# Edge records of a graph kernel: which order is scattered, which is placed by products, and when relation rows are gathered

### Which function is being tuned?

```python
N_NODES, D, E, R = 3125, 256, 53125, 500       # src, dst: (E,), edge_type: (E,)
x = LN(x + L0(x))      # one-head attention, summed by src: out[src] += att * h[dst]
x = LN(x + L1(x))      # three convolutions:  agg[dst] += xw[src] * norm
x = LN(x + L2(x))      # three four-head attentions with self loops, summed by dst
x = LN(x + L3(x))      # relation layer, summed by dst:
#   gate = sigmoid(rel[type] @ gate_w + gate_b)
#   m    = clifford_linear(h[src] * rel[type]) * gate * norm ;  agg[dst] += m
```

### Which lines change?

The order by dst is ranked first and its records, now with the edge type, are scattered. The order by src is ranked second and placed by products: only one value is placed, the dst node less 1562 and never zero, so each column needs one value row and not two. The gate stands between the two rankings, with its inputs loaded ahead and on a semaphore of their own. The ring of relation rows has its own buffer (it shared `early`). Of the 440 relation tiles, 120 are gathered in the front, as soon as the dst records are loaded: 60 are stored by the ScalarE queue ahead of all its later steps, 60 by the SyncE queue ahead of the low rows of the edge keys.

```diff
-REL_GAP = {1: (0, 65), 2: (65, 105), 3: (105, 145), 4: (145, 220)}
-REL_SPREAD = {1: (220, 290), 2: (290, 360), 3: (360, T)}
+REL_EARLY = 60
+REL_FRONT = 120
+REL_GAP = {4: (170, 220), 5: (280, 310), 6: (370, 390)}
+REL_SPREAD = {0: (120, 170), 1: (220, 280), 2: (310, 370), 3: (390, T)}
+ORDERS = ("dst", "src")
+MIDDLE = N // 2
...
-        RST = early[:, 0:RS * (D + 1)].rearrange("p (q d) -> p q d", d=D + 1)
+        RST = sb("RST", [P, RS, D + 1])
...
+        def relation_stores(eng, first, last):
+            for t in range(first, last):
+                q = t % RS
+                eng.wait_ge(rel_got[q], 16 * (t // RS + 1))
+                eng.dma_start(rel_rows[t, :, :], RST[:, q, :]).then_inc(rel_put[q], 16)
...  # SyncE
             for s_, turns in zip(s_sorted, STAGE_TURNS):
                 sp.wait_ge(s_, 16 * SC_U * turns)
+            sp.dma_start(rec["dst"][:, 0:T * 4], records.rearrange("(p t) f -> p (t f)", p=P)).then_inc(s_rec, 16)
             sp.wait_ge(s_rused, 1 + 2 * SC_TURNS)
             sp.dma_start(X3[:, 0:B - 1, :], x[0:(B - 1) * P, :].rearrange("(b p) d -> p b d", p=P)).then_inc(s_loadx, 16)
-            sp.dma_start(rec["src"][:, 0:T * 4], records.rearrange("(p t) f -> p (t f)", p=P)).then_inc(s_rec, 16)
...
+            relation_stores(sp, REL_EARLY, REL_FRONT)
             for n, o in enumerate(("src", "dst")):
                 sp.wait_ge(s_low, n + 1)
                 sp.dma_start(low_rows[o].rearrange("(c t) e -> t c e", t=CH),
...  # GpSimd
             pool.wait_ge(s_rec, 16)
+            pool.wait_ge(s_relst, 16)
+            relation_gathers(0, REL_FRONT)
...
-                if heads == H:
+                if kind == "attend":
                     relation_gathers(*REL_SPREAD[before(n, "attend")])
...  # TensorE, place
                     for k in range(VC):
-                        for part in range(2):
-                            ins = nc.tensor.matmul(ps[:, 1 + part, 0:T], V_lane[g][0:EP, k, part, :], V_tile[g][0:EP, k, :],
-                                                   start=first and k == 0, stop=last and k == VC - 1)
+                        ins = nc.tensor.matmul(ps[:, 1, 0:T], V_lane[g][0:EP, k, :], V_tile[g][0:EP, k, :],
+                                               start=first and k == 0, stop=last and k == VC - 1)
...  # ScalarE
+            relation_stores(act, 0, REL_EARLY)
             n_self = roots = n_zero = n_square = 0
             for step in PLAN:
...
-                    for t in range(*REL_SPREAD.get(l, (0, 0))):
-                        q = t % RS
-                        act.wait_ge(rel_got[q], 16 * (t // RS + 1))
-                        act.dma_start(rel_rows[t, :, :], RST[:, q, :]).then_inc(rel_put[q], 16)
+                    relation_stores(act, *REL_SPREAD[l])
...  # VectorE, place
-                L(v.tensor_scalar(a, S_typ, 15, None, ALU.bitwise_and))
-                L(v.tensor_scalar(b, S_src, P - 1, None, ALU.bitwise_and))
-                v.tensor_copy(S_q, a)
-                L(v.tensor_copy(S_f, b))
-                L(v.scalar_tensor_tensor(lo, S_q, float(P), S_f, ALU.mult, ALU.add))
-                L(v.tensor_scalar(a, S_typ, 4, None, ALU.logical_shift_right))
-                L(v.tensor_scalar(b, S_src, 7, None, ALU.logical_shift_right))
-                v.tensor_copy(S_q, a)
-                L(v.tensor_scalar(S_f, b, 1024.0, None, ALU.add))
-                L(v.scalar_tensor_tensor(hi, S_q, 32.0, S_f, ALU.mult, ALU.add))
+                L(v.tensor_copy(S_f, S_dst))
+                L(v.tensor_scalar(S_q, S_f, float(MIDDLE), None, ALU.is_ge))
+                L(v.scalar_tensor_tensor(value, S_f, -float(MIDDLE), S_q, ALU.add, ALU.add))
...
-                    v.tensor_scalar(V_tile[g][0:EP, k, :], V_iota[0:EP, :], V_st[st][:, 2, col:col + 1], None, ALU.is_equal)
-                    v.tensor_scalar(V_lane[g][0:EP, k, 0, :], V_iota[0:EP, 0:P], V_st[st][:, 3, col:col + 1],
-                                    V_st[st][:, 0, col:col + 1], ALU.is_equal, ALU.mult)
-                    return v.tensor_scalar(V_lane[g][0:EP, k, 1, :], V_iota[0:EP, 0:P], V_st[st][:, 3, col:col + 1],
-                                           V_st[st][:, 1, col:col + 1], ALU.is_equal, ALU.mult)
+                    v.tensor_scalar(V_tile[g][0:EP, k, :], V_iota[0:EP, :], V_st[st][:, 1, col:col + 1], None, ALU.is_equal)
+                    return v.tensor_scalar(V_lane[g][0:EP, k, :], V_iota[0:EP, 0:P], V_st[st][:, 2, col:col + 1],
+                                           V_st[st][:, 0, col:col + 1], ALU.is_equal, ALU.mult)
...  # the unpacking after the products: 16 operations become 4
...
-            rank(0, "src")
-            rank(1, "dst")
+            rank(0, "dst")
+            gate()
+            rank(1, "src")
             place()
```

More of the change, by code:

```diff
@@ L145, in gnn_program @@
         rel_rows = nc.dram_tensor("relation_rows", (T, P, D + 1), F32).ap()
-        records = nc.dram_tensor("records_src", (P * T, 4), I32).ap()
+        records = nc.dram_tensor("records_dst", (P * T, 4), I32).ap()
         X = sb("X", [P, B * D])
@@ L282, in gnn_program @@
         assert R_at + 9000 <= 2 * B * D
-        V4 = A[0:EP, 9 * EC:13 * EC].rearrange("p (f c) -> p f c", f=4)
-        V_st = [HY[0:EP, n * 4 * SC_U:(n + 1) * 4 * SC_U].rearrange("p (f c) -> p f c", f=4) for n in range(2)]
+        V4 = A[0:EP, 9 * EC:12 * EC].rearrange("p (f c) -> p f c", f=3)
+        V_st = [HY[0:EP, n * 3 * SC_U:(n + 1) * 3 * SC_U].rearrange("p (f c) -> p f c", f=3) for n in range(2)]
         V_at = 8 * SC_U + 24
@@ L289, in gnn_program @@
                   for n in range(2)]
-        V_lane = [HY[:, 5000 + n * VC * P:5000 + (n + 1) * VC * P].bitcast(F16).rearrange("p (c s n) -> p c s n", s=2, n=P)
+        V_lane = [HY[:, 5000 + n * VC * P:5000 + n * VC * P + VC * P // 2].bitcast(F16).rearrange("p (c n) -> p c n", n=P)
                   for n in range(2)]
@@ L296, in gnn_program @@
         V_s = HY[:, 0:T]
-        V_n = [HY[:, n * T:(n + 1) * T].bitcast(I32) for n in range(1, 6)]
         V_x = [HY[:, n * T:(n + 1) * T] for n in range(6, 10)]
@@ L330, in gnn_program @@
         s_sorted = [sem(f"sorted{k}") for k in range(2)]
-        s_rec, s_placed = sem("records_loaded"), sem("dst_records_placed")
+        s_rec, s_placed = sem("dst_records_loaded"), sem("src_records_placed")
         s_vst, s_vhot, s_vps, s_vsum, s_vsum_ps = (sem(n) for n in (
@@ L336, in gnn_program @@
         s_ohc = sem("bf16_rows_ready")
+        s_gatein = sem("gate_inputs_loaded")
         s_rhot, s_rturn, s_rcopy, s_rpre, s_rlook, s_rtaken, s_rused = (sem(n) for n in (
@@ L375, in gnn_program @@
         R4 = A[0:EP, 13 * EC:13 * EC + 4 * (D + 1)].rearrange("p (q d) -> p q d", d=D + 1)
-        R4t = A[0:EP, 0:4 * D].rearrange("p (q d) -> p q d", d=D)
+        R4t = G_flat[0:EP, 2700:2700 + 4 * D].rearrange("p (q d) -> p q d", d=D)
         assert 13 * EC + 4 * (D + 1) <= B * W
@@ L384, in load_blocks @@
             return regs
-        RAW_LOADS = 2 + len(VECS) + 3 + 1
+        RAW_LOADS = 2 + len(VECS)
         block = ctx.enter_context(nc.Block())
+        def relation_stores(eng, first, last):
[3 more added lines that the diff above has]
+                eng.dma_start(rel_rows[t, :, :], RST[:, q, :]).then_inc(rel_put[q], 16)
         @block.sync
@@ L415, in _ @@
             sp.dma_start(X3[0:LAST, B - 1, :], x[(B - 1) * P:N, :]).then_inc(s_loadx, 16)
-            for n, o in enumerate(("src", "dst")):
+            for n in range(3):
+                sp.dma_start(sc[:, n:n + 1], scalars[n].partition_broadcast(P)).then_inc(s_gatein, 16)
+            sp.dma_start(gw[:, :], gate_w.partition_broadcast(P)).then_inc(s_gatein, 16)
+            for n, o in enumerate(ORDERS):
                 sp.wait_ge(s_keyr, n + 1)
@@ L421, in _ @@
                 sp.dma_start(vec[n][:, :], vecs[n].partition_broadcast(P)).then_inc(s_loadx, 16)
-            for n in range(3):
-                sp.dma_start(sc[:, n:n + 1], scalars[n].partition_broadcast(P)).then_inc(s_loadx, 16)
-            sp.dma_start(gw[:, :], gate_w.partition_broadcast(P)).then_inc(s_loadx, 16)
             load_weight(0)
@@ L442, in _ @@
                 key_load(n, o, SC_TURNS - 1, 0)
+                if n == 0:
+                    sp.wait_ge(s_rel, 1)
+                    sp.dma_start(rel_table.rearrange("(q p) d -> p q d", p=EP), R4).then_inc(s_relst, 16)
             for s_, turns in zip(s_sorted, STAGE_TURNS):
                 sp.wait_ge(s_, 16 * SC_U * turns)
+            sp.dma_start(rec["dst"][:, 0:T * 4], records.rearrange("(p t) f -> p (t f)", p=P)).then_inc(s_rec, 16)
             sp.wait_ge(s_rused, 1 + 2 * SC_TURNS)
             sp.dma_start(X3[:, 0:B - 1, :], x[0:(B - 1) * P, :].rearrange("(b p) d -> p b d", p=P)).then_inc(s_loadx, 16)
-            sp.dma_start(rec["src"][:, 0:T * 4], records.rearrange("(p t) f -> p (t f)", p=P)).then_inc(s_rec, 16)
-            sp.wait_ge(s_rel, 1)
```

(129 more changed lines are left out.)

### What does the profiler show before the change?

How to read it: one execution, slowest core, us unless ns; L and a number is a source line. 1 busy time by engine, 2 the same in 40 slices (tenths; PEclk the granted TensorE clock), 3 DMA queues, 4 the chain that set the end, 5 groups by cost and what they waited for, 6 DMA issues and landing times.

```text
span 7403.4 us, 103717 instructions
## 1 busy us (share of the span) xinstructions
PE 4392.8 (59%) x26483; PEld 3042.8 (41%) x26483; DVE 5476.2 (74%) x13911; ACT 985.7 (13%) x1650; POOL 4495.6 (61%) x4446
## 2 busy tenths in 40 slices
PE   3425454577567747756774667655777456744554
PEld 2425322445444434434443544434444444423333
DVE  8999998788744464455446888889888888886665
ACT  0102000122210010001001022210222012210001
POOL 3888600377767767776777447742777337736771
PEclk9999997677766666656666778876887778866777
DMA  2213201333533343344336723345334633326662
GB/s 77 85 37 92 58 0 36 114 105 105 127 115 105 105 121 105 105 106 122 105 105 136 196 74 105 105 105 130 105 105 103 163 90 105 105 56 197 206 205 55
DMA packets 406561, 791.02 MB, mean 107 GB/s; under 512 B 94123, under 2 KB 245108, under 8 KB 400244
## 3 DMA queue, kind: packets, MB, share of 16 engines
q0 software_dynamic: 203680, 521.09, 27.0%
q1 hardware_dynamic: 171134, 240.19, 10.7%
q10 hardware_dynamic: 31680, 28.96, 1.2%
HBM read 699.21 MB, written 90.24 MB: 107 GB/s over the span
## 4 chain that ended last, share of the span: by engine, by line
POOL 32%; DVE 26%; issue 25%; PE 8%; DMA 6%; DVEq 1%; ACT 1%; POOLq 0%; ACTq 0%
POOL G L555 32%; DMA G<-node_table,rows 3%; DVE HY L1098 3%; PE ps L760 3%; DMA G<-node_table_scaled,rows 2%; DVE G L1499 2%; PE ps L812 1%; PE ps L809 1%; DVE HY L1159 1%; DVE HY L1487 1%; DVE HY L1156 1%; DVE HY L1157 1%; DVE acc L1376 1%; DVE OHK L1484 1%; PE ps L752 1%
## 5 line engine op out<-in xcount | busy, mean ns | idle before, releaser
L555 POOL DMA_INDIRECT G<-node_table,rows x3080 | 2912.7, 946 | 1813.0 <-issue 901.0
L1376 DVE TENSOR_TENSOR acc<-acc,ps 128x256 f32 (+2 forms) x3520 | 1489.8, 423 | 1061.3 <-PE ps L809 887.5
L812 PE MATMUL ps<-HY,OHA 128*128 128x264 f32 (+1 forms) x4400 | 1632.3, 517 | 924.7 <-DVE HY L1365 567.0
L812 PEld LDWEIGHTS ps<-HY,OHA 128*128 128x128 f32 x4400 | 998.8, 247 | 1362.4 <-DVE HY L1365 757.8
L809 PE MATMUL ps<-G,OHA 128*128 128x256 f32 x2640 | 1202.2, 604 | 518.3 <-DMA G<-node_table,rows 475.7
L809 PEld LDWEIGHTS ps<-G,OHA 128*128 128x128 f32 x2640 | 701.4, 293 | 1018.1 <-DVE acc L1376 642.1
L1365 DVE TENSOR_TENSOR HY<-G,ps 128x512 f32<-128x512 f32 x880 | 603.2, 686 | 264.0 <-DMA G<-node_table,rows 238.4
L571 POOL DMA_INDIRECT early<-relation_table,rec_dst x440 | 514.1, 1168 | 438.0 <-DMA relation_rows<-early 345.8
L534 POOL DMA_INDIRECT records_src<-stage,idx x425 | 610.7, 1437 | 143.8 <-issue 121.9
L555 POOL DMA_INDIRECT G<-node_table_scaled,rows x440 | 430.7, 979 | 245.2 <-issue 124.5
L693 PE MATMUL ps<-parts_a,HY 128*128 128x100 bf16 (+1 forms) x5280 | 336.5, 234 | 293.9 <-DVE HY L1487 293.9
(11 more groups left out here) (388 smaller groups left out, 5574.0 us busy)
## 6 DMA issues: line engine op xcount, KB each, us to landing
HY<-relation_rows SPq DMA_DIRECT2D x55, 1028.0 KB, 5.9
G<-node_table,rows POOLq DMA_INDIRECT x3080, 2.8
OHA<-peer_low_rows_dst SPq DMA_DIRECT2D x165, 256.0 KB, 4.9
relation_rows<-early SPq DMA_DIRECT2D x220, 128.5 KB, 3.6
relation_rows<-early ACTq DMA_DIRECT2D x220, 128.5 KB, 5.3
X<-key_rows_src SPq DMA_DIRECT2D x25, 1037.6 KB
X<-key_rows_dst SPq DMA_DIRECT2D x25, 1037.6 KB
node_table<-HY SPq DMA_DIRECT2D x7, 3200.0 KB, 13.7
```

Source lines behind the costliest of these rows:

```text
L555: pool.indirect_dma_start(out=d_(k), out_offset=None, in_=t_, in_offset=bass.IndirectOffsetOnAxis(ap=rows[:, k, c_:c_ + 1], axis=0)).then_ ...
L812: last = nc.tensor.matmul(ps[:, bank, 0:w], OH[:, s, :], M[:, s, 0:w], start=True, stop=True)
L1376: v.tensor_tensor(part, part, ps[:, k % BANKS, 0:w], ALU.add).then_inc(s_psfree, 1)
```

### How long did it take before?

| | before |
|---|---|
| median of three runs | 7411.44 us |
| the profiled execution | 7405.41 us |
| its span | 7403.4 us |
| VectorE busy | 5476.2 us (74%) |
| GpSimd busy | 4495.6 us (61%) |
| TensorE matmul busy | 4392.8 us (59%) |
| ScalarE busy | 985.7 us (13%) |
| last scatter of records starts | 891.20 us |
| record placing on VectorE | 846.6 to 1183.4 us |
| first gather of pass 0 | about 1394 us |

### What happened to the run time?

The kernel now needs 1.3% less time.

| | before | after |
|---|---|---|
| median | 7410.0 us (4 runs) | 7310.76 us (4 runs) |
| the profiled execution | 7405.41 us | 7307.2 us |
| its span | 7403.4 us | 7305.3 us |
| VectorE busy | 5476.2 us | 5382.5 us |
| TensorE matmul busy | 4392.8 us | 4393.5 us |

The ratio is 0.9866, with a 95% interval of 0.9854 to 0.9879: 99 us faster, forecast 7308 us.

A forecast was written before the change was run, and what follows sets the result against it. VectorE was taken to set the end until the first gather of the first pass; 96 us from row builds plus 8 from packing less 1 for gathers gave 7411.4 - 103 = 7308 us, with 7288 to 7342 us expected 8 times in 10.

The forecast's parts named there:

- Price by start spacing: Placing loop on VectorE: one of three row builds goes, 425 times 0.225 us between starts, 96 us gained.
- Packing and unpacking, 8 us: Outside the placing loop: packing and unpacking two fields loses some twenty operations net, about 0.4 us each, 8 us gained.
- The gate only changes place: The gate moves to another place on the same engine: nothing gained or lost.
- TensorE's halved products bring nothing: Placing: halving the products frees TensorE, which waits there, so nothing is gained.
- Gathers in the gaps were hidden: Gaps between first passes: GpSimd waited 31.9 us for the table after the relation gathers, so moving them gains nothing.
- The ring in the front keeps up: Front: 120 relation tiles at 1.66 us, from about 903 to 1102 us, stored with little lost.
- The 50 tiles of the first spread: First spread of relation tiles: they need 83 us in a stretch of 120.
- The strongest way to a slower kernel: Front ring at 3.0 us a tile: low rows leave at 1263 us, product some 140 us late, 7448 us; slower overall: 0.04.
- 1 us for all side effects of the gathers: Front and first spread: 1 us lost in all to relation tiles delaying queued loads and stores.
- The sum: Whole kernel: 96 + 8 - 1 = 103 us gained, from 7411.4 to 7308 us.

### Why was the prediction right?

**The main cause.** VectorE builds one 128-wide row less for each of 425 columns, in a loop that it alone fills. The loop went from 302.2 to 213.0 us. With the second row build put back alone, read by nobody, the kernel took 7405.2 us against 7310.8 us, and of the gain of 99 us 5 were left. With one row and one product left out of the kernel before and nothing moved, the loop fell by 91.5 us, and the first product began 92.7 us earlier.

**Price by start spacing: right.** The prediction took the 0.22 to 0.23 us between starts as the price of a row, not its 0.55 us from start to end: 96 us. Where nothing runs beside the loop, a turn of five columns takes 3.52 us before and 2.41 us after: 1.11 / 5 = 0.222 us a row, 94.4 us for 425. By the duration it would have been over 230 us.

**Packing and unpacking, 8 us: right.** It put some twenty short operations at 0.4 us each. Setup and tail of the placing took 3.75 + 5.13 = 8.9 us less.

**The gate only changes place: right.** It takes 6.5 us between the rankings, where the placing begins 5.65 us later than before, and frees 6.1 us behind the placing.

**TensorE's halved products bring nothing: right.** With a second product per column put back the loop took 213.4 us against 213.0. In the changed kernel the granted clock in the loop is 0.72 of 2.4 GHz as a mean of the stretch (its levels are 2.4 and 1.2 GHz) against 1.00 before, and the products stay off the path even so. With the second row build put back alone, so that the products stay halved, the gain goes.

**Gathers in the gaps were hidden: right.** GpSimd waited 31.9 us for the node table behind them before and waits 138.6 us now, and the gap went from 128.6 to 127.3 us. With the old schedule put back into the changed kernel the time was 7305.3 us, so the gain does not hang on it. The prediction looked at GpSimd only. The node table and the relation rows leave by the same SyncE queue, and there the margin was smaller: the last relation store ended 16 us ahead of the table's. With one row and one product left out of the kernel before, and so with other relation rows gathered, the 65 stores took 123.1 us in place of 102.8, and the table waited 4 us for them.

**The ring in the front keeps up: right, its rate a little off.** Its start was put at 903 us, from a last scatter at 891; the kernel before has that at 895.7 us, and the first front gather started at 910.5. Tiles were put at 1.66 us, from a gap, and took 1.44 us. The 120 stores were through at 1086.6 us, forecast 1102, and the low rows left at 1101.3 us, 15 us behind the last of them. The 50 tiles of the first spread, put at 83 us, took 95.7 us in ScalarE's queue and were through 45 us before the first gather of pass 0. The strongest way to a slower kernel, 3.0 us a tile, was far from happening.

**1 us for all side effects of the gathers: mis-sized.** This term measured 6.0 us. The prediction looked at queues and deadlines only, and not at what a gather's issue does to VectorE meanwhile. The loop took 213.0 us with 111 of the 120 gathers beside it and 207.1 us with the old schedule. In the changed kernel the rows that overlap a gather's issue take 7 us more than such rows with nothing beside them. The Trainium skill, GPSIMD Engine Reference, section Specifications, says that GpSimd's SBUF interfaces are shared with VectorE and that VectorE instructions in a 2-port perf mode contend for them. The trace agrees that VectorE loses time while GpSimd issues: a 440-wide row took 0.264 us to the next start on average and 0.49 at most, in place of 0.243. No run tells the shared interface from another effect of the same gathers, and none shows in which mode these rows run.

**The sum.** In us: 89.2 (loop: 94.4, less 5.2 for GpSimd beside it; scatters beside it count in both kernels) + 8.9 (packing) + 0.5 (gate) = 98.6, against 96 + 8 - 1 = 103 forecast and 99 measured. The total came out near partly by luck. Loop and gathers together won 5.8 us less than the 95 forecast, while packing and gate won 1.4 us more than the 8. What is left, 1.7 us lost in the edge keys, 3.0 won up to the table of pass 1 and 1.8 lost from there to the end, is within what one trace can differ from another: from the first product to that table the changed kernel took 842.5 us, and 847.7 us with the second product put back, though the two are the same kernel there.

### What carries over to other kernels?

Price a short instruction in a dense loop by the spacing of starts of its neighbours; the mean duration moved from 571 to 334 ns here with no change in the spacing. Work that already hides behind another engine's wait brings nothing when it is moved, and can cost where it lands: the 120 gathers moved to the front, most of them beside a full VectorE, took 6 us from its loop. Look for the hidden work in every queue that it uses; here it had 32 us to spare on GpSimd and 16 in SyncE's queue. When an experiment leaves out data that later stages gather by, read its price at a point ahead of those stages, and look at what that point itself waits for.

### What did the runs show of the hardware?

VectorE's 16-bit 440-wide `tensor_scalar` is slowed while GpSimd issues an indirect DMA: over the loop its spacing has a mean of 0.264 us and a maximum of 0.49 beside a relation gather, and a mean of 0.243 with nothing beside it. 128-wide rows go from 0.219 to 0.224 us.

GpSimd's issues can take longer too. A scatter of records takes 1.19 us beside the placing rows (at 895.66 us in the kernel before), and 2.54 us beside VectorE's 2176-wide compares, which read two inputs from SBUF. Timelines of the kernel before, GpSimd and VectorE:
```profile
466.91 2.54 POOL L534 DMA_INDIRECT records_src<-stage,idx  x1 [0.30 <-issue]
465.98 2.42 DVE L1243 TENSOR_TENSOR G<-iota_n,acc 125x2176 bf16<-125x2176 f32 x1
468.82 2.42 DVE L1243 TENSOR_TENSOR G<-iota_n,acc 125x2176 bf16<-125x2176 f32 x1
```
No run takes these compares away, so that they are the cause is read from the overlap alone.

The granted TensorE clock over 860 to 1060 us was 1.00 with two products a column and 0.72 with one in the changed kernel, and 1.00 again where a second row build filled VectorE and the products were still one. The view of windows with the second row build and one product:
```profile
860.00:1060.00 200.00, 110.77 (x275) 32.09 (x275) 200.00 (x891) 1.28 (x1) 132.74 (x131) 1.00 0.66 156
```
So fewer matmuls in a stretch do not by themselves go with the lower clock: 275 of them had 1.00 and 401 had 0.72. Nor does the lower clock need the relation gathers: with the old schedule, and none of them beside the loop, it was 0.78. What sets it is left open.

With other node and relation rows gathered from pass 1 on, at the same number of gathers, each of passes 1 to 6 ended 5 to 6 us sooner behind its last gather, while the issuing of the gathers took as long as before. Which property of the rows does this was not tried.
